# Attention and routed experts on one core: one attention pipeline that pauses for the experts, results scattered to token order and added by GpSimd, exponential applied while evicting the transposes

## The diff under test

- There is one attention pipeline over all 32 tiles. After step 18 of its loop it stops where it is, all 71 expert tiles run (no interleaving, all tiles in the same PSUM banks), and it goes on with step 19. A step has four parts in the same order on every engine, and the pipeline is one step shorter (a lag of 4 in place of 5).
- ScalarE applies the exponential when it evicts the transposed scores from PSUM. The exponential ahead of the transposes is gone, and so is its plain copy.
- A slot row carries its destination as well: the index of token and rank. After an expert tile GpSimd scatters its 128 rows to token order in DRAM by one indirect DMA; a slot without a token has an index out of bounds, and its row is dropped. The ring of slot tiles has 8 places in place of 4, and a place is loaded again when the result of its tile has landed.
- The two results of each token are read back by plain DMAs in six groups of tiles. GpSimd adds the two, and then the sum to the accumulator; VectorE adds neither, and there is no gather. The output is stored by group.
- ScalarE reads the slot's weight from the slot row; its copy of the weight is gone.

```diff
 def everything(...):
-    for k in range(-2, HALF):
-        attention(k, ...)
-        between(k)
-    ...            # head of the experts between the last steps, experts, tail between the first steps
-        second_attention(HALF + i, ...)
+    for n in range(-2, TILES + LAG):                     # LAG = 4
+        for part in range(4):
+            attention(n, part, lambda s: 0 <= n - s < TILES)
+        between(n)
+        if n == EXPERTS_BEHIND:                          # 18
+            for k in range(SLOT_TILES + EXPERTS_LAG):
+                experts(k, lambda s: 0 <= k - s < SLOT_TILES)
...
 # sync: slot tiles in, results back, output
-    sp.wait_ge(slot_w_ready, m * 2 - 2)
-    load_slots(m, b)
-    ...
-    sp.wait_ge(ys_ready, m * 2 + 2)
-    sp.dma_start(yg_t[:, bass.ds(m * 2, 2), :], ys[:, 2 * b:2 * b + 2, :]).then_inc(ys_out[b], 16)
+    for q in range(SLOT_PAIRS):
+        for m in (2 * q - XS_RING, 2 * q - XS_RING + 1):     # XS_RING = 8, RING = 4
+            if m >= 0:
+                sp.wait_ge(res_out[m % RING], 16 * (m // RING + 1))
+        load_slots(q)
+    ...
+    for g in range(len(GROUPS) - 1):                     # GROUPS = 0, 8, 16, 24, 28, 30, 32
+        ts = slice(GROUPS[g], GROUPS[g + 1])
+        for k in range(TOP_K):
+            sp.dma_start(got[k][:, ts, :], y_t[k][:, ts, :]).then_inc(got_in[g], 16)
+    for g in range(len(GROUPS) - 1):
+        ts = slice(GROUPS[g], GROUPS[g + 1])
+        sp.wait_ge(tile_done, g + 1)
+        sp.dma_start(out_t[:, ts, :], acc[:, ts, :]).then_inc(out_done, 16)
...
 # gpsimd
-    for t in range(TILES):
-        ...
-        for k in range(TOP_K):
-            pool.indirect_dma_start(got[k][:, t, :], None, yg_dram,
-                                    bass.IndirectOffsetOnAxis(ap=pos[:, k, t:t + 1], axis=0)).then_inc(gathered[m % 2], 16)
+    for m in range(SLOT_TILES):
+        u, w = m % XS_RING, m % RING
+        pool.wait_ge(scaled, m + 1)
+        pool.indirect_dma_start(y_dram, bass.IndirectOffsetOnAxis(ap=xs[:, u, ICOL:ROW].bitcast(I32), axis=0),
+                                ys[:, w, :], None, bounds_check=TOP_K * TOKENS - 1,
+                                oob_is_err=False).then_inc(res_out[w], 16)
+    for g in range(len(GROUPS) - 1):
+        ts = slice(GROUPS[g], GROUPS[g + 1])
+        pool.wait_ge(got_in[g], 32)
+        pool.tensor_tensor(got[1][:, ts, :], got[0][:, ts, :], got[1][:, ts, :], ALU.add).then_inc(part_done, 1)
+        pool.wait_ge(part_done, g + 1)
+        pool.wait_ge(acc_done, GROUPS[g + 1])
+        pool.tensor_tensor(acc[:, ts, :], acc[:, ts, :], got[1][:, ts, :], ALU.add).then_inc(tile_done, 1)
...
 # tensor, attention
-    pe.wait_ge(exp_done, n - 1)
+    pe.wait_ge(sub_done, n - 1)
     wait_from(pe, pT_ready, n - 2)
     for s in range(8):
         mm = pe.transpose(t_ps[:, s, :], pr[...], ident)
...
 # tensor, experts
+    if n == 0:
+        pe.wait_ge(acc_done, EXPERTS_BEHIND - 3)
+    if n == 1:
+        pe.wait_ge(pT_ready, EXPERTS_BEHIND - 1)
+    if n == 2:
+        pe.wait_ge(yT_ready, EXPERTS_BEHIND - 2)
...
+    if n == SLOT_TILES + EXPERTS_LAG - 1:
+        pe.wait_ge(xsT_ready, SLOT_TILES)
+        pe.wait_ge(hT_ready, SLOT_TILES)
+        pe.wait_ge(biased, SLOT_TILES)
...
 # scalar, attention
     act.wait_ge(t_done, n - 1)
-    act.copy(pT[:, b, :, :], t_ps[:, :, :]).then_inc(pT_ready, 1)
+    act.activation(pT[:, b, :, :], t_ps[:, :, :], ACT.Exp, scale=SCALE).then_inc(pT_ready, 1)
...
-    act.wait_ge(sub_done, n)
-    act.activation(pr[:, a, :, :], pr[:, a, :, :], ACT.Exp, scale=SCALE).then_inc(exp_done, 1)
...
 # scalar, experts
-    act.copy(slot_w[:, u:u + 1], xs[:, u, C:ROW]).then_inc(slot_w_ready, 1)
-    act.activation(ys[:, w, :], ys[:, w, :], ACT.Copy, scale=slot_w[:, w:w + 1]).then_inc(ys_ready, 1)
+    act.activation(ys[:, m % RING, :], ys[:, m % RING, :], ACT.Copy,
+                   scale=xs[:, m % XS_RING, WCOL:ICOL]).then_inc(scaled, 1)
...
 # vector, the order of a step of attention:
-    # add projection, reciprocal, products or shuffle, scale values, rotate, maximum, difference
-    # and in the second pipeline, two additions of expert results around them:
-    dve.tensor_tensor(pair, pair, got[k][:, m * 2:m * 2 + 2, :], ALU.add).then_inc(tile_done if k else part_done, 1)
+    # shuffle | products or rotate | maximum, difference | reciprocal, add projection, scale values
```

More of the change, by code:

```diff
@@ L46 @@
 SLOTS = SLOT_PAIRS * 2 * P
-ROW = C + 1
+RING, XS_RING = 4, 8
+ROW = C + 2
+WCOL, ICOL = C, C + 1
+NOWHERE = 1 << 20
 FAR = -3.0e38
@@ L83, in constants @@
         k[CHUNK * r:CHUNK * (r + 1), K_SUM + GRP // 2 + HD * r:K_SUM + GRP // 2 + HD * (r + 1)] = 1.0
+    for c in range(TOP_K):
+        k[:, K_TOKEN + c * TILES:K_TOKEN + (c + 1) * TILES] = c * TOKENS + np.arange(TILES)[None, :] * P + row[:, None]
     return k
@@ L223, in build, with everything @@
         BY_DVE = TILES - 4
[L224 to L229, removed]
-            for k in range(-2, HALF):
-                attention(k, lambda s: 0 <= k - s < HALF)
-                between(k)
[L236 to L250, removed]
+        def everything(attention, experts, between):
+            for n in range(-2, TILES + LAG):
[5 more added lines that the diff above has]
+                        experts(k, lambda s: 0 <= k - s < SLOT_TILES)
@@ L252, in wait_from @@
         def wait_from(eng, semaphore, value):
-            if not isinstance(value, int) or value > 0:
+            if value > 0:
                 eng.wait_ge(semaphore, value)
[L257 to L267, removed]
@@ L349, in _, with load_slots @@
[L349 to L356, removed]
+            def load_slots(q):
+                sp.dma_start(xs[:, 2 * q % XS_RING:2 * q % XS_RING + 2, :], xg_t[:, 2 * q:2 * q + 2, :]).then_inc(
+                    xs_in[q % (XS_RING // 2)], 16)
@@ new lines, in _ @@
+            for h in range(2):
+                sp.wait_ge(scattered[h], 16 * TILES)
+            for q in range(SLOT_PAIRS):
[3 more added lines that the diff above has]
+                load_slots(q)
+            for r in range(RING):
+                sp.wait_ge(res_out[r], 16 * ((SLOT_TILES - 1 - r) // RING + 1))
+            y_t = y_dram.rearrange("(k t p) c -> k p t c", k=TOP_K, p=P)
@@ L380, in scatter @@
             def scatter(k, h):
-                for t in range(h * HALF, (h + 1) * HALF):
+                for t in range(h * TILES // 2, (h + 1) * TILES // 2):
                     pool.indirect_dma_start(xg_dram, bass.IndirectOffsetOnAxis(ap=pos[:, k, t:t + 1], axis=0),
@@ L393, in _ @@
+                pool.tensor_copy(xn[:, ts, ICOL:ROW].bitcast(I32),
+                                 kc[:, K_TOKEN + TILES + ts.start:K_TOKEN + TILES + ts.stop].rearrange("p (t a) -> p t a", a=1)
+                                 ).then_inc(reindexed, 1)
                 pool.wait_ge(second_weights, h + 1)
+                pool.wait_ge(reindexed, h + 1)
                 scatter(1, h)
[L397 to L402, removed]
@@ L453, in route_counts, with scores @@
                     pe.wait_ge(route, ROUTE_READ)
[L455 to L463, removed]
+            def scores(m, groups):
+                here = P * (m % 2)
+                for g in groups:
+                    gs = slice(GRP * g, GRP * (g + 1))
+                    for c in range(2):
+                        cs = slice(CHUNK * c, CHUNK * (c + 1))
+                        ks = slice(here + CHUNK * c, here + CHUNK * (c + 1))
+                        mm = pe.matmul(s_ps[cs, NJ * g:NJ * (g + 1), :], rot[gs, m // 2 % 2, 0, ks], km[gs, m // 2 % 2, :, ks],
+                                       start=True, stop=True)
+                return mm
@@ new lines, in attention @@
+            def attention(n, part, has):
+                if n == -2 and part == 0:
+                    pe.wait_ge(wT_copied, WT_COPIES)
+                if part == 0:
+                    if has(1):
+                        pe.wait_ge(km_ready, 2 * ((n - 1) // 2) + 2)
+                        wait_from(pe, sub_done, n - 1)
+                        scores(n - 1, (0, 2)).then_inc(s_half, 1)
+                    if n % 2 == 0 and has(-2):
+                        pair = (n + 2) // 2
+                        wait_from(pe, prod_done, pair)
+                        for s in range(2):
+                            mm = pe.matmul(qk2_ps[:, s, :], wqk[:, s, :], xnT[:, 2 * pair * P:2 * (pair + 1) * P], start=True, stop=True)
+                        mm.then_inc(qk_done, 1)
+                if part == 1:
+                    if has(2):
+                        wait_from(pe, vbd_ready, n - 2)
+                        pe.matmul(v_ps[:, 0, :], xnT[:, (n - 2) * P:(n - 1) * P], wv[:, :], start=True, stop=True).then_inc(v_done, 1)
+                    if has(1):
+                        pe.wait_ge(s_half, n)
+                        scores(n - 1, (1, 3)).then_inc(s_done, 1)
+                if part == 2 and has(2):
+                    pe.wait_ge(sub_done, n - 1)
```

(156 more changed lines are left out.)

215 lines of the change are left out of this document (55 added, 160 removed).

## The computation

```python
xn = layernorm(x)
out = x + attention(xn, w_attn, w_proj) + experts(xn, gate_w, gate_b, w1, b1, w2, b2)

def attention(x, w_attn, w_proj):      # 16 heads of 8, chunks of 64 tokens, no mask
    q, k, v = split(x @ w_attn.T)
    q, k = rope(q), rope(k)            # angles by position in the chunk
    p = softmax(q @ k.T / sqrt(8))     # within each chunk of 64
    return (p @ v) @ w_proj.T

def experts(x, gate_w, gate_b, w1, b1, w2, b2):   # 8 experts, hidden 512, top 2
    topv, topi = top_k(x @ gate_w + gate_b, 2)
    w = softmax(topv)
    # each token: sum over its two experts of w * (gelu(x @ w1[e] + b1[e]) @ w2[e] + b2[e])
```

## Baseline

| quantity | value |
| --- | --- |
| time, median of 3 runs | 397.83 us (396.63 to 398.35) |
| the profiled execution's own time | 399.16 us |
| its span in the trace | 397.3 us |
| mean granted clock of TensorE | 0.902 of full speed |
| busy: PE / DVE / ACT / POOL | 320.7 / 289.9 / 241.7 / 133.7 us |
| busy of 45 us from 85 to 130 us (first attention): PE / DVE / ACT | 36.05 / 38.43 / 29.79 us |
| busy of 126 us from 167 to 293 us (experts): PE / DVE / ACT | 123.47 / 80.22 / 97.86 us |
| busy of 80 us from 310 to 390 us (second attention): PE / DVE / ACT | 67.43 / 71.34 / 49.76 us |
| busy of 15 us from 130 to 145 us: PE, granted clock | 4.38 us, 0.50 |
| load of two slot tiles, from issue to landing, median | 2.2 us |

### Profiler output for the unedited kernel

The page is one execution under the profiler, slowest core; times in us unless marked ns, Lnnn a source line. Parts: engine busy times, 40 slices in busy tenths (PEclk is TensorE's granted clock), DMA queues, the critical chain, the costliest instruction groups (busy, mean ns, idle before and its releaser), DMA issues. The chain is left out here.

```text
span 397.3 us, 10728 instructions
## 1 busy us (share of the span) xinstructions
PE 320.7 (81%) x3808; PEld 262.5 (66%) x3808; DVE 289.9 (73%) x618; ACT 241.7 (61%) x719; POOL 133.7 (34%) x147
## 2 busy tenths in 40 slices
PE   0865499888896086999999999999968997798882
PEld 0853256555554076999999999999944675555561
DVE  5877798999997045666666666666765799999895
ACT  3811346677675044677787887878665566656660
POOL 3500047777777500000000000000004777777740
PEclk9995559999999559999999999999997789989896
DMA  8999951111111101122222222222201123223321
GB/s 234 213 184 145 322 155 54 57 55 51 52 55 57 56 12 28 54 66 70 70 65 69 75 75 66 68 70 71 63 29 33 50 68 79 73 71 81 82 68 54
DMA packets 48705, 32.80 MB, mean 83 GB/s; under 512 B 4080, under 2 KB 45456, under 8 KB 48656
## 3 DMA queue, kind: packets, MB, share of 16 engines
q1 hardware_dynamic: 44560, 23.72, 25.7%
q0 software_dynamic: 4096, 8.43, 7.4%
HBM read 16.40 MB, written 15.73 MB: 81 GB/s over the span
## 5 line engine op out<-in xcount | busy, mean ns | idle before, releaser
L409 POOL DMA_INDIRECT sb_xn<-slot_results,sb_pos x32 | 30.9, 966 | 175.5 <-DMA slot_results<-sb_ys 166.1
L649 ACT ACTIVATE sb_hT<-t_ps,sb_wl 128x128 f32<-128x128 f32 x252 | 71.8, 368 | 27.0 <-PE t_ps L544 27.0
L383 POOL DMA_INDIRECT slot_rows<-sb_xn,sb_pos x64 | 62.1, 971 | 53.8 <-DVE sb_late L843 34.7
L957 DVE COPY sb_wl<-sb_expert_weights 128x1156 f32 x71 | 54.2, 763 | 27.0 <-issue 27.0
L467 PE MATMUL s_ps<-sb_km,sb_rot 32*64 32x256 f32 x512 | 47.6, 443 | 29.6 <-DVE sb_probs L931 29.4
L555 PE MATMUL y_ps<-sb_wl,sb_hT 128*128 128x128 f32 x504 | 66.8, 276 | 1.2 <-DVE sb_ys L975 0.6
L544 PE MATMUL t_ps<-sb_xsT,sb_wl 128*128 128x128 f32 x504 | 66.8, 276 | 0.1
L555 PEld LDWEIGHTS y_ps<-sb_wl,sb_hT 128*128 128x128 f32 x504 | 61.4, 192 | 1.8 <-issue 0.9
L544 PEld LDWEIGHTS t_ps<-sb_xsT,sb_wl 128*128 128x128 f32 x504 | 61.2, 192 | 0.4 <-DVE sb_xsT L967 0.3
L631 ACT COPY sb_probsT<-t_ps 128x1024 f32<-128x1024 f32 x32 | 32.4, 1013 | 30.0 <-PE t_ps L496 30.0
L640 ACT ACTIVATE sb_probs<-sb_probs 128x1024 f32<-128x1024 f32 x32 | 33.8, 1056 | 20.3 <-DVE sb_probs L931 20.3
(11 more groups left out here) (104 smaller groups left out, 449.1 us busy)
## 6 DMA issues: line engine op xcount, KB each, us to landing
slot_rows<-sb_zeros SPq DMA_DIRECT2D x1, 4644.0 KB, 32.9
sb_xs<-slot_rows SPq DMA_DIRECT2D x36, 129.0 KB, 2.2
slot_results<-sb_ys SPq DMA_DIRECT2D x35, 128.0 KB, 1.8
sb_expert_weights<-in_L_ffn_w SPq DMA_DIRECT2D x1, 2048.0 KB, 36.3
sb_expert_weights<-in_L_ffn_w SPq DMA_DIRECT2D x8, 256.0 KB, 5.8
out<-sb_acc SPq DMA_DIRECT2D x16, 128.0 KB
sb_acc<-in_L_attn_x SPq DMA_DIRECT2D x3, 384.0 KB, 5.9
slot_rows<-sb_xn,sb_pos POOLq DMA_INDIRECT x64, 2.3
```

The costliest lines, as they stand in the source:

```text
L383: pool.indirect_dma_start(xg_dram, bass.IndirectOffsetOnAxis(ap=pos[:, k, t:t + 1], axis=0), xn[:, t, :], None).then_inc(scattered[h], 16)
L409: pool.indirect_dma_start(got[k][:, t, :], None, yg_dram, bass.IndirectOffsetOnAxis(ap=pos[:, k, t:t + 1], axis=0)).then_inc(gathered[m % ...
L649: ins = act.activation(hT[:, a, f, :], hidden_bank(n, a, f), ACT.Gelu, bias=wl[:, (u - 1) % RING, W_B1 + f:W_B1 + f + 1])
L957: dve.tensor_copy(wl[:, u:u + 1, :], wall[:, bass.ds(e, 1), :]).then_inc(wl_ready, 1)
```

## Measured

Faster: a run takes 1.4% less time than it did.

| quantity | before | after |
| --- | --- | --- |
| time, median of 11 runs | 396.88 us (394.48 to 402.28) | 400.65 us (391.27 to 404.90) |
| ratio after / before | | 0.986, 95% interval 0.982 to 0.990 |
| the same, in a second series (medians of 13 and 10 runs) | 397.22 us | 400.63 us, ratio 0.996, interval 0.990 to 1.002 |
| span of the profiled execution | 397.3 us | 397.1 us (own time 398.89 us) |
| busy: PE / DVE / ACT / POOL | 320.7 / 289.9 / 241.7 / 133.7 us | 318.7 / 279.9 / 202.9 / 174.0 us |

In short: 39 us less work on ScalarE, 10 us less on VectorE, and no time gained worth the name, where 20 us had been forecast.

What follows compares the result with a forecast made beforehand. VectorE was taken to bound attention and TensorE the experts. A gain of 20 us up to the last maximum and 3 us after it took 397.8 to 375; 2 us for bubbles made 377 us, range 367 to 389.

Steps and rivals of the forecast that it cites:

- the allowance for the ring: Expert tiles: reloading a place after its scatter lands leaves almost no slack in seven tiles; 3 us allowed.
- the way to lose: Experts: the ring binds them at 2.3 us a tile, costing 25 us, time near 402 us; chance of slower 0.03.
- Attention with rotation: Attention pipeline: bound by VectorE, at 5.34 us a step.
- the last 14 tiles: Attention after the experts, tiles 18 to 31: 13 steps at 5.34 us, less 2 us for final steps without rotation.
- The place of the exponential: Attention: the exponential leaves ScalarE and the latency before the transposes, neither limiting the pace; counted as nothing.
- The two steps of attention more ahead of the experts: Before the experts: steps 17 and 18 fill TensorE's gap from near 125 us, waiting for slot scatters, the last starting at 134.9.
- The 2 us allowed for bubbles in VectorE's new order: VectorE in attention: the reciprocal waits for values of the same step; 2 us added to the time.
- the experts end near 293 us: End of the expert tiles: near 293 us, as before, after a start near 147 and with 3 us for the ring.
- the last maximum ahead of the experts near 143: Attention before the experts: step 18 has its maximum near 143 us, and the experts start near 147.

## Looking back

### Why the prediction of 377 us was wrong

**The main cause of the outcome.** The change does save some 25 us (397.2 to 371.6 us, once the ring of slot tiles has 16 places), and gives them back in the experts with its ring of 8. A place of the ring is loaded again only when the scatter of its tile's results has landed, and TensorE stood waiting for that load 17 times while the experts ran, 18.4 us in all. The expert tiles started 2.27 us apart in place of 1.90, which makes 25.6 us from the first tile to the last. The waits themselves are 18.4 of these; each cost about 0.2 us more in the tiles beside it (4.33 us from 214.23 to 218.56 is 1.90 + 2.27 + 0.16), and 3.3 us went to tiles at a granted clock of 0.5 after two of the long waits. With nothing altered but 16 places in the ring the kernel took 371.6 us against 400.6, and 10 places were enough for 373.7 us. This is shown; the rival reading, that the scatters themselves slow the experts through GpSimd or DMA traffic, is ruled out by the ring of 16, which does all of them at 1.90 us a tile.

**The step that failed: the allowance for the ring.** The prediction saw this loop, found almost no slack in it, and allowed 3 us; the term measured 25.6 us. It took 2.3 us for a scatter's landing from that of the slot rows and 2.2 us for the load, and set them against seven tiles. The whole loop can be added up from the traces. With 16 places, where nothing stalls the tiles, it is 9.1 us from the transpose of a pair's second tile to the start of its scatter, and mostly 2.4 to 3.1 us from there to the landing. In the changed kernel it is 0.1 us to the issue of the load and from its landing to the transpose, and 2.2 us for the load. That is 13.8 us or more, and seven tiles of 1.90 us are 13.3. So the slack was not near zero but half a microsecond short even with an early landing, and late landings came on top. That the tight loop might bind at 2.3 us a tile stood there as the way to lose, at 402 us and with a chance of 0.03 for slower; the tiles came at 2.27 us and the median at 400.65. So the mechanism named there was right and its price nearly so; the mistake was to price a margin near zero as nearly free. A median of 2.3 us for the scatters to the slots has landings of up to 3.4 us beside it in the same line of the profile; where there is no slack, each late landing is paid.

**Two sizes of wait.** The common one: mostly every fourth tile waits about half a microsecond, so that 4 tiles whose own work is 7.6 us take 8.4 us, as from 244.97 to 253.33. It is the steady excess of the loop. With plain stores in place of the scatters, which start 0.5 us sooner and land 2.2 us after their start, it nearly vanished: the tiles went at 1.99 us and the kernel at 377.4 us (one execution). The long one, about 2 us, comes in five of the six cases when one of the 16 data packets of a scatter is late. The packet records of the changed kernel's trace, read out packet by packet, show what was ahead of it:

```
16 KB packet of queue q8 (instruction)   late packet of the scatter (q0)   TensorE's next wait
181.0 us, 1.54 us, ends 182.5            starts 182.55                     2.80 us, until 186.3
213.9 us, 1.26 us, ends 215.2            starts 215.18                     2.27 us, until 218.6
232.3 us, 0.93 us, ends 233.2            starts 233.21                     1.70 us, until 236.4
262.7 us, 1.26 us, ends 264.0            starts 263.98                     2.24 us, until 267.8
278.7 us, 1.09 us, ends 279.8            starts 279.82                     2.22 us, until 283.3
296.8 us, 1.43 us, ends 298.2            starts 298.21                     2.05 us, until 301.6
```

Each late packet starts within 0.03 us of the end of a 16 KB instruction packet, and all six long waits have one. For five of them the scatter lands 4.0 to 4.6 us after its start. The fourth, until 267.8, is mostly of another kind: there the landing took 3.2 us, but the scatter had started 2.0 us after ScalarE had made its tile, where 0.8 is usual, and SyncE issued the load 0.4 us after the landing, where 0.1 is usual. The scatter of this tile, number 49 from 0, starts as late with 16 places too; why is not shown. In a second profile of the same kernel there are seven long waits, one of them at the same tile, and an instruction packet ends within 0.1 us ahead of a late packet for each. (An instruction packet that met no scatter, as at 201.1, cost nothing.) The Trainium skill, Runtime: NRT & Kernel Launch, section Instruction fetch mechanics, has each engine's sequencer refill its instruction buffer by its own DMA queue in blocks of 16 KiB, and calls the cost of crossing a block's boundary mostly hidden. This trace agrees on the size (31 packets and 0.51 MB on q8), and shows a cost in another place, at the kernel's own packets behind such a block. That a semaphore counts as landed only when all 16 DMA engines have posted is in DMA: Bandwidth & Descriptors of the Trainium skill, section Why a DMA increments its semaphore by 16 and not by 1; the trace agrees: of the scatter issued at 211.95, 15 data packets had ended by 214.05 and their updates had come by 214.4, and its 16th update came at 216.3. No run took the instruction packets away, so this link rests on the match of times, not on an experiment; with 16 places such late packets occur as well and cost nothing.

**A term that was missing: GpSimd's drain.** The prediction ended with the last store. GpSimd's closing drain, an instruction at the end of the program that was still running when all work was done, took 7.2 us past its last addition and nothing hid it, since the change had given GpSimd the last addition: the span ended 5.6 us after the store had landed. With the additions of the last two groups on VectorE (and the ring of 16) the time went from 371.6 to 365.5 us. The kernel before has a drain of the same kind, 6.6 us past its last gather, under VectorE's work; it could have been read there.

**What held.** Attention with rotation is bound by VectorE: steps of 5.31 us, where 5.34 were forecast, and 67.7 us for the last 14 tiles, where 67.4 were. (There two deviations cancel: the last three steps, without rotation, took 4.37 us each and waited for TensorE, 2.8 us less in all where 2 were forecast, and one early step took 6.2 us.) The place of the exponential gains next to nothing, as forecast: with 16 places and the exponential put back ahead of the transposes the kernel took 372.9 us (372.3 to 375.5) against 371.6 (371.1 to 373.1), and 0.5 us more at the end of the trace. The two steps of attention more ahead of the experts did fill most of the time in which TensorE had waited for the scatters to the slots: the wait ahead of the first expert tile fell from 13.5 to 3.3 us. The experts start at 142.8 us, still behind a load that waits for the last of these scatters, which starts at 138.1, 3.2 us later than before. The 2 us allowed for bubbles in VectorE's new order did not show.

**Errors that cancel.** The forecast had the experts end near 293 us; with 16 places the last matmul ends at 280.9, because they start 4 to 5 us earlier than estimated, go at 1.90 us, not 1.95 (3.5 us over 71 tiles), and need none of the 3 us allowed. The early start is a slip of one step: the forecast put the last maximum ahead of the experts near 143, but with 14 tiles left behind them it is tile 17's, and at 5.34 us a step from 105.80, tile 11's, that comes at 137.8; it came at 137.45. That the ring of 16 lands at 371.6, near the 377 foretold, is thus partly luck: some 12 us too many in the experts, and nearly 6 us of drain that the forecast left out.

**What stays open.** The executions of the changed kernel spread from 391 to 405 us, those with 16 places from 371.1 to 373.1. The number and the place of late landings may differ between executions, at some 2 us each, but both profiles of the changed kernel are near 400 us and have six and seven long waits, so no trace shows what a run of 391 us does.

### What to carry to other kernels

When a change turns "buffer read" into "result landed in DRAM" as the condition for loading a buffer again, add up the loop with its latest landings, not its medians, count it from the buffer's first reader to its next one, and give the ring a place or a pair more than that: here 10 places in place of 8 were worth 27 us, and no work was removed. A wait that is a small share of a busy engine's time is still the limit if it recurs every few tiles; look at the spacing of starts, not at busy time. Before the last instruction of a kernel is moved to another engine, look how long that engine's closing drain lasts in the profile.

### What the runs showed of the hardware

- GpSimd's drain at the end of a program ends 7.2 us after its last instruction where that was an addition (three profiles: 389.7 to 396.9, 361.9 to 369.1, 366.7 to 373.9), although its last indirect DMA lay over 70 us back. The drains of VectorE, TensorE and ScalarE took 0.3, 0.5 to 0.8 and 1.1 us in them.
- A 16 KB packet of instructions took 0.9 to 1.5 us, and in the changed kernel a packet of a scatter, 0.2 us long in the median, started six times just as one ended, itself 0.4 to 0.5 us long there; five of the six scatters landed 4.0 to 4.6 us after their start and one after 3.2 us, the others after 2.1 to 3.3 us, but for one of 3.7 us at the end. That the one held up the other is read from the times alone.
- GpSimd issues the indirect scatter of results in 1.17 us (median), the earlier one to the slots in 0.96, and a plain store of the same tile in 0.91; the scatter of results starts 0.77 us after ScalarE has made its tile, the plain store 0.29 us after it.
